# Column attention: the mask bias moves from a VectorE addition into the PSUM accumulation of the scores

**Profiler page.** How to read it: one execution, slowest core, us unless ns; L and a number is a source line. 1 busy time by engine, 2 the same in 40 slices (tenths; PEclk the granted TensorE clock), 3 DMA queues, 4 the chain that set the end, 5 groups by cost and what they waited for, 6 DMA issues and landing times.

```text
span 221.3 us, 5778 instructions
## 1 busy us (share of the span) xinstructions
PE 200.4 (91%) x1991; PEld 153.7 (69%) x1991; DVE 178.7 (81%) x399; ACT 157.7 (71%) x278; POOL 93.8 (42%) x121
## 2 busy tenths in 40 slices
PE   0478987899999999999999999999999999999972
PEld 0464466677787777777877877877778778688662
DVE  6265638697989988898889889888998899788872
ACT  7224967869778778697697787786976977877530
POOL 8203357283492472652834924726528346000000
PEclk9999999999999999999999999999999999999998
DMA  6930000000000001000000000000000000100001
GB/s 127 210 59 0 0 0 3 1 1 3 0 4 24 3 1 27 0 23 1 0 24 0 0 24 0 0 24 0 24 0 0 24 0 0 27 1 15 13 3 47
DMA packets 3935, 3.95 MB, mean 18 GB/s; under 512 B 1569, under 2 KB 3489, under 8 KB 3921
## 3 DMA queue, kind: packets, MB, share of 16 engines
q1 hardware_dynamic: 3744, 3.64, 7.1%
q0 software_dynamic: 96, 0.10, 0.8%
q10 hardware_dynamic: 80, 0.02, 0.1%
HBM read 2.16 MB, written 1.57 MB: 17 GB/s over the span
## 4 chain that ended last, share of the span: by engine, by line
PE 65%; ACT 13%; issue 7%; DVE 7%; DMA 3%; SPq 1%; POOL 1%; ACTq 0%; DVEq 0%; POOLq 0%
PE bank L738 15%; PE bank L705 13%; PE bank L761 9%; PE bank L795 7%; ACT vdiag L416 7%; PE bank L776 6%; PE bank L748 4%; ACT probs L445 3%; DMA x_sb<-in_x 3%; PE bank L696 3%; ACT probsT L438 3%; PE bank L713 3%; PE bank L718 3%; PE bank L638 2%; DVE row_max L547 1%
## 5 line engine op out<-in xcount | busy, mean ns | idle before, releaser
L738 PE MATMUL bank<-z_sb,xdiag 128*128 128x256 f32 x192 | 51.8, 392 | 1.3 <-issue 0.9
L526 DVE TENSOR_TENSOR scored<-bank,bias_all 128x512 f32<-128x512 f32 x48 | 33.1, 691 | 11.2 <-PE bank L738 9.7
L445 ACT ACTIVATE probs<-probs 128x512 f32<-128x512 f32 x48 | 30.3, 631 | 13.4 <-DVE probs L552 13.0
L738 PEld LDWEIGHTS bank<-z_sb,xdiag 128*128 128x128 f32 x192 | 33.4, 189 | 7.5 <-ACT z_sb L410 1.3
L416 ACT ACTIVATE vdiag<-bank 64x512 f32<-64x512 f32 x48 | 28.5, 594 | 13.3 <-PE bank L713 13.0
L705 PE MATMUL bank<-xsplit,wz 128*128 128x512 f32 x96 | 35.3, 456 | 0.7 <-DVE xsplit L511 0.6
L552 DVE TENSOR_TENSOR probs<-scored,row_max 128x512 f32<-128x512 f32 x48 | 34.2, 711 | 1.7
L410 ACT ACTIVATE z_sb<-bank 128x512 f32<-128x512 f32 x48 | 28.5, 594 | 6.1 <-PE bank L705 6.1
L547 DVE TENSOR_REDUCE row_max<-scored 128x8 f32<-128x512 f32 x48 | 32.6, 679 | 0.1
L761 PE MATMUL bank<-ident,probs 128*128 128x128 f32 x192 | 29.5, 276 | 2.6 <-ACT probs L445 1.6
L438 ACT ACTIVATE probsT<-bank 128x512 f32<-128x512 f32 x48 | 28.6, 596 | 4.3 <-PE bank L761 3.2
(11 more groups left out here) (94 smaller groups left out, 294.4 us busy)
## 6 DMA issues: line engine op xcount, KB each, us to landing
x_sb<-in_x SPq DMA_DIRECT2D x6, 256.0 KB, 6.7
out_y<-x_sb SPq DMA_DIRECT2D x24, 64.0 KB, 2.0
w_in<-in_L_conv_wv SPq DMA_DIRECT2D x2, 64.0 KB, 5.6
w_in<-in_L_conv_wg SPq DMA_DIRECT2D x2, 64.0 KB, 5.8
wqk_in<-in_L_conv_wq SPq DMA_DIRECT2D x1, 64.0 KB, 6.8
wqk_in<-in_L_conv_wk SPq DMA_DIRECT2D x1, 64.0 KB, 7.2
wo_sb<-in_L_conv_wo SPq DMA_DIRECT2D x2, 32.0 KB
bias_rows<-bias_parts SPq DMA_DIRECT2D x3, 12.0 KB, 4.6
```

The costliest lines, as they stand in the source:

```text
L445: nc.scalar.activation(e, e, ACT.Exp).then_inc(probs_ready, 1)
L526: nc.vector.tensor_tensor(scored[:, k % 2, :, :, :], SCORE[:].rearrange("p (r q t) -> p r q t", r=2, q=HP), bias_all[:, :, bass.ds(j, 1), ...
L738: done = nc.tensor.matmul(SCORE[:, r * HP * S:(r + 1) * HP * S], xdiag[:, b, i, r, :], z_sb[:, b, :, c:c + S], start=True, stop=True)
```

**Old kernel.**

| | us |
|---|---|
| time, median of three runs | 221.67 |
| profiled execution, span | 221.3 |
| TensorE matmul (PE) busy | 200.4 (91%) |
| TensorE weight load (PEld) busy | 153.7 (69%) |
| VectorE (DVE) busy | 178.7 (81%) |
| ScalarE (ACT) busy | 157.7 (71%) |
| GpSimd (POOL) busy | 93.8 (42%) |
| VectorE addition of the mask, L526, 48 times | 33.1 |
| VectorE maximum, L547, 48 times | 32.6 |
| VectorE subtraction, L552, 48 times | 34.2 |

**Task.**

```python
x_in = x
x = _layernorm(jnp.swapaxes(_gn(x), -2, -3), ln_g, ln_b)
bias = (1000000000.0 * (swapaxes(msa_mask) - 1.0))[..., :, None, None, :]
gate = sigmoid((x @ wg + bg).reshape(*shp, 8, 32))
q, k, v = (x @ wq) / sqrt(32), x @ wk, x @ wv        # 8 heads of 32
aff = einsum('brshc,brthc->brhst', q, k) + bias
w = softmax(aff, axis=-1)
out = einsum('brhst,brthc->brshc', w, v) * gate
return x_in + swapaxes(out.reshape(*shp, 256) @ wo + bo)
```

**Change tried.** The three bf16 parts of the mask lie in the first three partitions of `bias_rows`, whose other partitions VectorE clears at the start. For each tile a bf16 matmul with `pick_bias` (ones in three rows, zeros in the others) writes the bias to the whole score bank, and the score matmuls add to it. The maximum and the subtraction read PSUM. The tiles alternate between two score banks; the output has one bank where it had two, and its addition to x stands first in its slot. `bias_all`, the spreading matmuls, their copies, and `scored` are gone.

```diff
-        ones_bf = sb("ones_bf", [BIAS_PARTS, P], BF16)
+        pick_bias = sb("pick_bias", [P, P], BF16)
...
-        bias_rows = sb("bias_rows", [BIAS_PARTS, 2, PAIRS, S], BF16)
-        bias_all = sb("bias_all", [P, 2, PAIRS, S])
+        bias_rows = sb("bias_rows", [P, 2, PAIRS, S], BF16)
...
-        scored = sb("scored", [P, 2, 2, HP, S])
...
-        PROJ, SCORE, TURN, MIX, BACK, OUT = bank[0:2], bank[2], bank[4], bank[5], bank[6], [bank[7], bank[3]]
+        PROJ, SCORE, TURN, MIX, BACK, OUT = bank[0:2], bank[2:4], bank[4], bank[5], bank[6], bank[7]
...
+            sp.wait_ge(rows_zero, 1)
...
-            nc.gpsimd.memset(ones_bf[:], 1.0).then_inc(const_ready, 1)
+            nc.gpsimd.memset(pick_bias[:], 0.0).then_inc(const_ready, 1)
...
+            pool.wait_ge(const_ready, 6)
+            nc.gpsimd.memset(pick_bias[0:BIAS_PARTS, :], 1.0).then_inc(const_ready, 1)
...
-            def keep_bias(n):
-                act.wait_ge(bias_spread, n + 1)
-                nc.scalar.activation(bias_all[:].rearrange("p h r s -> p (h r s)")[:, bias_columns(n)],
-                                     BIAS_BANKS[n][:], ACT.Copy).then_inc(bias_kept, 1)
-
-            for n in range(2):
-                keep_bias(n)
...
-            for n in range(2, BIAS_CHUNKS):
-                keep_bias(n)
...
+            nc.vector.memset(bias_rows[:], 0.0).then_inc(rows_zero, 1)
             nc.vector.memset(xdiag[:], 0.0).then_inc(xdiag_set, 1)
...
+            def add_to_x(n):
+                dve.wait_ge(projected, TPG * (n + 1))
+                dve.wait_ge(norm_step, NORM_STEPS * (n + 1))
+                y = x_sb[:, bass.ds(n * TPG, TPG), :].rearrange("p t c -> p (t c)")
+                nc.vector.tensor_tensor(y, OUT[:, 0:TPG * C], y, op=ALU.add).then_inc(y_ready, 1)
...
+                    if summed(k, first) is not None and k < TPI + DRAIN - 1:
+                        add_to_x(GPI * it + summed(k, first))
...
-                    if k < TPI:
-                        dve.wait_ge(scores_done, j + 1)
-                        if first and j == 0:
-                            dve.wait_ge(bias_kept, BIAS_CHUNKS)
-                        if positive(j - 1):
-                            dve.wait_ge(shifted, j - 1)
-                        nc.vector.tensor_tensor(
-                            scored[:, k % 2, :, :, :], SCORE[:].rearrange("p (r q t) -> p r q t", r=2, q=HP),
-                            bias_all[:, :, bass.ds(j, 1), :].rearrange("p r o t -> p r (o t)").unsqueeze(2)
-                            .broadcast_to([P, 2, HP, S]), op=ALU.add).then_inc(biased, 1)
...
-                        dve.wait_ge(biased, j + 1)
-                        nc.vector.reduce_max(row_max[:, k % 2, :], scored[:, k % 2, :, :, :].rearrange("p r q t -> p (r q) t"),
+                        dve.wait_ge(scores_done, j + 1)
+                        nc.vector.reduce_max(row_max[:, k % 2, :], SCORE[k % 2][:].rearrange("p (n t) -> p n t", t=S),
                                              axis=AXIS.X).then_inc(max_ready, 1)
                         dve.wait_ge(max_ready, j + 1)
                         if positive(j - 1):
                             dve.wait_ge(turned, j - 1)
                         nc.vector.tensor_tensor(
-                            probs[:, k % 2, :, :, :].rearrange("p q r t -> p r q t"), scored[:, k % 2, :, :, :],
+                            probs[:, k % 2, :, :, :].rearrange("p q r t -> p r q t"),
+                            SCORE[k % 2][:].rearrange("p (r q t) -> p r q t", r=2, q=HP),
                             row_max[:, k % 2, :].rearrange("p (r q) -> p r q", r=2).unsqueeze(3).broadcast_to([P, 2, HP, S]),
                             op=ALU.subtract).then_inc(shifted, 1)
...
-                    if summed(k, first) is not None:
-                        n = GPI * it + summed(k, first)
-                        dve.wait_ge(projected, TPG * (n + 1))
-                        dve.wait_ge(norm_step, NORM_STEPS * (n + 1))
-                        y = x_sb[:, bass.ds(n * TPG, TPG), :].rearrange("p t c -> p (t c)")
-                        nc.vector.tensor_tensor(y, out_of(summed(k, first) % GPI), y, op=ALU.add).then_inc(y_ready, 1)
+                    if summed(k, first) is not None and k == TPI + DRAIN - 1:
+                        add_to_x(GPI * it + summed(k, first))
...
-            pe.wait_ge(bias_moved, 16 * BIAS_PARTS)
-
-            def spread_bias(n):
-                before = [m for m in range(n) if BIAS_BANKS[m] is BIAS_BANKS[n]]
-                if before:
-                    pe.wait_ge(bias_kept, before[-1] + 1)
-                rows = bias_rows[:].rearrange("p h r s -> p (h r s)")[:, bias_columns(n)]
-                nc.tensor.matmul(BIAS_BANKS[n][:], ones_bf[:], rows,
-                                 start=True, stop=True).then_inc(bias_spread, 1)
-
-            spread_bias(0)
             products(0)
-            spread_bias(1)
             pe.wait_ge(gn_step, 6)
             nc.tensor.matmul(bank[0][:, 0:2 * C], ones[0:C, :], gn_diag[:].rearrange("p n c -> p (n c)"),
                              start=True, stop=True).then_inc(gn_sum, 1)
             products(1)
...
-                            pe.wait_ge(bias_kept, BIAS_CHUNKS)
-                        if positive(j):
-                            pe.wait_ge(biased, j)
+                            pe.wait_ge(bias_moved, 16 * BIAS_PARTS)
+                        if positive(j - 1):
+                            pe.wait_ge(shifted, j - 1)
+                        nc.tensor.matmul(SCORE[k % 2][:], pick_bias[:],
+                                         bias_rows[:, :, bass.ds(j, 1), :].rearrange("p r o t -> p r (o t)").unsqueeze(2)
+                                         .broadcast_to([P, 2, HP, S]), start=True, stop=False)
                         for r in range(2):
                             c = i * P + r * S
-                            done = nc.tensor.matmul(SCORE[:, r * HP * S:(r + 1) * HP * S], xdiag[:, b, i, r, :],
-                                                    z_sb[:, b, :, c:c + S], start=True, stop=True)
+                            done = nc.tensor.matmul(SCORE[k % 2][:, r * HP * S:(r + 1) * HP * S], xdiag[:, b, i, r, :],
+                                                    z_sb[:, b, :, c:c + S], start=False, stop=(r == 1))
                         done.then_inc(scores_done, 1)
 
...
+                        if t == 0 and positive(GPI * it + kn // TPG):
+                            pe.wait_ge(y_ready, GPI * it + kn // TPG)
                         for h2 in range(2):
                             for r in range(2):
                                 rows = slice(r * S, r * S + S)
-                                done = nc.tensor.matmul(out_of((kn // TPG) % 2)[rows, t * C:t * C + C], gated[:, kn % 2, h2, rows],
+                                done = nc.tensor.matmul(OUT[rows, t * C:t * C + C], gated[:, kn % 2, h2, rows],
                                                         wo_sb[:, h2, :], start=(h2 == 0), stop=(h2 == 1))
```

More of the change, by code:

```diff
@@ L152, in msa_column_attention @@
             sem("gn_turned"), sem("gn_counted"), sem("gn_step"), sem("gn_sum"), sem("gn_pow"))
-        bias_spread, bias_kept = sem("bias_spread"), sem("bias_kept")
+        rows_zero = sem("rows_zero")
         norm_step, norm_stat = sem("norm_step"), sem("norm_stat")
@@ L159, in msa_column_attention @@
         emptied = [sem("emptied0"), sem("emptied1")]
-        scores_done, biased, max_ready, shifted, probs_ready, turned, probsT_ready = (
-            sem("scores_done"), sem("biased"), sem("max_ready"), sem("shifted"), sem("probs_ready"), sem("turned"),
+        scores_done, max_ready, shifted, probs_ready, turned, probsT_ready = (
+            sem("scores_done"), sem("max_ready"), sem("shifted"), sem("probs_ready"), sem("turned"),
             sem("probsT_ready"))
@@ L188, in back_bank @@
             return PROJ[1] if last and kn == TPI - 1 else BACK
-        BIAS_CHUNKS = R * S // 512
-        BIAS_BANKS = [bank[n] for n in (2, 2, 6, 7, 2, 6, 7, 2, 6, 7, 2, 6)]
         PRODUCT_BANKS = [bank[n] for n in (1, 3, 4, 5)]
-        def bias_columns(n):
-            first = (n % 2) * PAIRS * S + n // 2 * 512
-            return slice(first, first + 512)
         def slot_uses(k, last):
@@ L228, in summed @@
             return k // TPG - 2 if k % TPG == 0 and not first else None
-        def out_of(b):
-            return OUT[b][:, 0:TPG * C]
         def each_iteration(eng, body):
@@ L663, in products @@
                 prod.then_inc(prod_done, 1)
-            pe.wait_ge(const_ready, 6)
+            pe.wait_ge(const_ready, 7)
             pe.wait_ge(wT_kept, 2)
-            pe.wait_ge(bias_moved, 16 * BIAS_PARTS)
-            def spread_bias(n):
-                before = [m for m in range(n) if BIAS_BANKS[m] is BIAS_BANKS[n]]
-                if before:
-                    pe.wait_ge(bias_kept, before[-1] + 1)
```

(7 more changed lines are left out.)

**Effect.** Slower: a run takes 2.1% more time than it did.

The changed kernel took 226.27 us, the median of four runs (225.82 to 226.61), against 221.68 us for the kernel before (221.59 to 221.80): a ratio of 1.0209, with an interval of 1.0192 to 1.0225. It is 4.6 us slower. The profiled execution has a span of 224.0 us; in every run for which both are listed, the time is 1.8 us above the span, so the profiled execution of before, with its span of 221.3 us, was about 1.4 us slower than the timed ones, and only medians and the steady middle are compared here.

What follows compares the result with a forecast made beforehand. The prediction took TensorE to set the pace, busy 39.53 of 40 us in the middle. It summed 221.7 + 8.5 to 11.3 for mask matmuls + 0.5 for clearing to a likeliest 231 us, range 227 to 235 us.

Steps and rivals of the forecast that it cites:

- The price of one matmul: Each tile's added 512-column matmul on TensorE: 0.235 us, half of a 0.47 us fp32r pair; all 48 would be 11.3 us.
- the count of matmuls that are absorbed: Of each four mask matmuls one should be absorbed, leaving 36 x 0.235 = 8.5 us, up to 11.3 us.
- ScalarE's stretch: In the v slots, the chain leaves TensorE for ScalarE's copies of v (0.60 us) and exp (0.64 us), until the transposes.
- My argument on VectorE: In each of 48 tiles, VectorE's removed 0.69 us mask addition waits for TensorE's scores; the next slot does not wait for it.
- My sum: Whole kernel: 221.7 + 8.5 to 11.3 for mask matmuls + 0.5 us for clearing, likeliest 231 us.
- The rest of the change: Outside the added matmuls and the clearing: no saving from VectorE's removed additions or the start's removed mask matmuls and copies.
- The way that I called the strongest to the other side: TensorE's busy time hides waits for VectorE; freed of 33 us of additions, they vanish: 219 us; chance of faster 0.06.
- The start: Removing 12 mask matmuls and 12 copies saves nothing; clearing the mask rows ahead of VectorE's first work costs perhaps 0.5 us.

**Why the prediction was wrong.**

A slot is one of the four tiles of a group and is named by what TensorE fills in it for later tiles: v, the gates, z0 and z1, or z2 and z3. Lengths of slots are averages over the middle of the profiled executions.

**The main cause of the 4.6 us is the added matmul on TensorE.** The kernel before with only a 128x512 bf16 matmul of zeros added ahead of each tile's scores took 226.25 us, as the changed kernel's 226.27 us, from 221.7 us (221.96 us in the runs beside it). The forecast of 231 us (227 to 235) had the direction and the engine right and the loss twice too large.

**The price of one matmul was right.** I took 0.235 us from a pair of 512-column fp32r matmuls. Behind a fill the chain shows 0.22 to 0.23 us, and issuing each mask matmul twice made the v, z0/z1 and z2/z3 slots 0.21 to 0.22 us longer. The Trainium skill gives 512 / 2.4 + 2.5 ns, about 216 ns, for the gap of an isolated matmul of 512 columns at the full clock ("TensorE: Matmul & The Clock Gate", Back-to-back issue gap); the trace agrees with 0.22 us.

**The step that failed is the count of matmuls that are absorbed.** I let one of four fall into ScalarE's stretch and put the other three on the path at the full price, 8.5 to 11.3 us. Per group, four matmuls take 0.88 us of TensorE, and the group grew by 0.29 us from the kernel before to the changed one, and by 0.28 us when only the matmul of zeros was added. The rest went into waits, and they differ by slot:

- Gate slot: 4.39 us before, 4.37 us changed, 4.36 us with two mask matmuls. This one I had: TensorE waits for ScalarE's copies of v and its exp (in the kernel before, the exp ended at 113.04 us and the transposes that need it began at 113.08 us).
- z0/z1 slot: 3.68 us before, 3.71 us changed. TensorE waited about 0.16 us for VectorE's low part of x (seven such waits, 1.1 us in all, between 60 and 190 us), and the mask matmul, which comes ahead, fills that wait. My argument on VectorE looked at its addition of the mask alone, and saw only that this addition waits for the scores; the wait is for another instruction of VectorE. Taking the addition away did not shorten the slot (3.68 us without mask matmuls): in the kernel before, ScalarE's copy ended at 116.29 us and the subtraction that forms the low part began at 116.34 us, ahead of the addition.
- v slot: 3.56 to 3.64 us, 0.08 us for a matmul of 0.22 us. Behind the short matmuls of the mix, the four score matmuls took 1.00 us from start to start; behind the mask matmul they take 0.86 us, as behind a fill. How much of this is the loading of weights and how much the draining of the mix was not separated.
- z2/z3 slot: 3.57 to 3.77 us, nearly the full price. Of the 0.22 us, 0.05 us went into a wait for VectorE's scaling of the attention output, which all eight of these slots of the kernel before had.

In the changed kernel, half of the mask matmuls cost nothing clear of noise and the other half their full price. With 24 of them in the gate and z0/z1 slots only, it took 220.37 us (0.992 of the kernel before, as without any: 220.17 us), and a group took 15.03 us against 14.99 us. With 24 in the other two it took 224.86 us (1.015), and a group took 15.45 us. My sum had each on the path cost the same.

**The rest of the change was set to nothing, which holds only with the matmul in.** Without the mask matmuls the changed kernel is 1.8 us faster than before, from the z2/z3 slot (3.57 to 3.44 us) and the v slot (3.56 to 3.50 us). In the z2/z3 slot, 0.05 us is the wait for VectorE's attention output, which is gone; the other parts were not taken apart. With one matmul a tile nothing of the gain is left: a group takes 15.48 us with VectorE's addition and 15.49 us without it. Put into the kernel without mask matmuls, the matmul costs 0.14 us in the v slot and 0.33 us in the z2/z3 slot. That last is more than the matmul's own 0.22 us. The other 0.10 us lies between the first matmul of the mix and the first of the next slot (0.61 us without mask matmuls, 0.71 us with them, 0.68 us in the kernel before), and its cause is not shown. The way that I called the strongest to the other side, VectorE's freed time paying for the matmuls, is worth 1.8 us at most, against 6.1 us that the mask matmuls cost in the changed kernel.

**The start.** I gave 0.5 us for clearing the mask rows. The first transposes of the layer norm's output came at 26.68 us in the profiled execution, 0.71 us later than before, but so did the end of the transposes of x as it landed (14.98 against 14.28 us): from there to the first transposes it takes 11.70 us in both, with the twelve matmuls that spread the mask and without them. In the kernel without mask matmuls, which clears the rows too, those first transposes came at 25.99 us, 0.02 us later than before, and in the kernel before with the matmul of zeros, which clears none, at 26.75 us. So the clearing costs nothing that repeats.

**What stays open.** The growth of the groups is 3.5 us and the loss 4.6 us, or 4.1 to 4.3 us against the later runs of the kernel before. In the profiled executions, the stretch from the first matmul of the first tile to the end grew by 3.4 us (188.3 to 191.6 us). So the other 1.1 us is not in the first and last slots; it lies ahead of the first tile or in the differences between executions, which no run took apart.

**What to carry to other kernels.**

When work is added to the engine that paces a kernel, count its price slot by slot, not by the engine's share of busy time: here a 0.22 us matmul added to the kernel before cost 0.0 us in the slot that waits for ScalarE, 0.03 to 0.04 us in the one that waits for VectorE, 0.08 us behind short matmuls and 0.17 to 0.20 us in the nearly full one. For each slot, ask which wait comes behind the place where the new instruction stands. And work taken off an engine that is little waited for buys little: 33 us of additions less on VectorE, with the rest of the change, bought 1.8 us, and nothing once the matmul was in.

**What the runs showed of the hardware.**

The first eight z matmuls of 512 fp32r columns, which run once near the start, took very different times from one execution to the next, though the profile has the granted clock at 1.00 in most of these stretches: 3.66 us in the profiled execution of before, 2.29 us in that of the changed kernel, 2.40 us in that of before with the matmul of zeros. In the kernel with mask matmuls in the gate and z0/z1 slots they took 3.48 us, and there the view by stretch shows 0.50, the level of 1.2 GHz, ahead of them, and 0.87 from 29 us on. The clock had fallen between 17 and 18 us (0.57 in that stretch), in which TensorE did nothing, after 0.72 us of work in the microsecond before (stretch, length, busy us of PE, PEld, DVE, ACT and POOL, granted clock, DMA):

```profile
26.00:29.00 3.00, 3.00 (x13) 2.74 (x12) 1.28 (x3) 1.67 (x3) 1.62 (x3) 0.50 0.00 0
29.00:36.00 7.00, 5.88 (x25) 4.29 (x24) 2.76 (x6) 4.80 (x9) 5.79 (x9) 0.87 0.00 0
```

The changed kernel had as little work for TensorE there (1.43 us between 20 and 24 us, none between 24 and 26 us), and its granted clock reads 1.00 throughout. The eight z matmuls started 0.43 us apart in the kernel before, at a granted clock of 1.00, and 0.43 us apart under the reading of 0.50, but 0.23 us apart in the changed kernel. So the reading and the rate of the matmuls do not agree in that stretch of the kernel before, and no run shows why.

A spread of 1.4 us at the start is nearly the spread of the kernel before in the later runs (221.36 to 222.92 us), and nearly the 1.8 us that the rest of the change is worth without its matmuls.
